# A second attention layer with every value tile split in two and one idle TensorE product behind each score product

## The chip, the cores and the metric

The kernel runs on the 8 cores of one Trainium2 chip, two dies of four cores. Each core computes half of the output columns of one of four batches; both cores of a batch run all of the attention, and no core talks to another. The time is that of the slowest core in device microseconds, so lower is better.

## What is computed

Two layers of a gated block on x of shape (4, 512, 256) with a context of the same shape. Each adds a gated attention and then a gated feed-forward part. The change is in the second layer's attention, all in fp32:

```python
Q = (query @ Wq.T + bq).reshape(B, SQ, H, Dh).transpose(0, 2, 1, 3)
K = (key_value @ Wk.T + bk).reshape(B, SKV, H, Dh).transpose(0, 2, 1, 3)
V = (key_value @ Wv.T + bv).reshape(B, SKV, H, Dh).transpose(0, 2, 1, 3)
scores = jnp.einsum('bhqd,bhkd->bhqk', Q, K) / scale
weights = jax.nn.softmax(scores, axis=-1)
attn = jnp.einsum('bhqk,bhkd->bhqd', weights, V)
attn = attn.transpose(0, 2, 1, 3).reshape(B, SQ, H * Dh)
return attn @ Wo.T + bo
```

With 16 heads of 16 columns and 512 queries and keys. The first layer's attention has a relative bias and is followed by a feed-forward part; the second is followed by a mixture of experts.

## The kernel before

The program is four stages one after the other: `attention_layer(0)`, `ffn_layer`, `attention_layer(1)`, `expert_layer`. Within a stage each engine (TensorE as `pe`, ScalarE as `act`, VectorE as `dve`, GpSimd as `pool`, the DMA queue as `sp`) runs a list of its own, in the order written, and waits on semaphores.

An attention layer goes over 16 heads `c`, each with four tiles `j` of 128 keys by 512 queries. Per tile:

- TensorE makes the scores (`scores`, L594) in one of two PSUM banks, `sbank[n % 2]`, for which the exponential of the tile two back must be done. ScalarE takes the exponential into `prob` (L746), in fp32.
- A split tile: `prob` is used as a bf16 half, read in place from its upper 16 bits, and a remainder in fp16, `remn = prob - high`. The remainder is made on DVE (`remainder`, L875) or on GpSimd (L1051). Then TensorE makes eight small products per tile, four pairs of L629 and L631, against values that are split in three bf16 parts.
- A full tile (`is_whole`): no remainder is made, and TensorE makes four products in fp32 (L625) of `prob` with fp32 values `v32`. Which tiles these are stands in `WHOLE[layer]` (by `kt`), from head `WHOLE_FROM[layer]` up to head 11: in the second layer tiles 1 and 3 of heads 2 to 11.
- The value products of a tile come six tiles behind its scores (`LAG`).

The softmax's maximum per query is computed exactly and ahead: in even `j` of head `c`, TensorE makes two products of keys and queries (L579, one step) for head `c + 4`, and DVE reduces them (L856). Two banks are used in turn, so the products of a step wait for the reduce two steps before. GpSimd negates and cuts the maxima of two heads (L1032 to L1040), TensorE turns them (L637), ScalarE copies them (L758) and a DMA puts them beside the queries, from where the score product subtracts them.

`on_dve` and `on_pool` deal out the remainders of split tiles. In the second layer of before a head of 2 to 11 has two: tile 2 on GpSimd, and tile 0 on DVE in even heads, on GpSimd in odd ones. Heads 12 to 15 have four, three on DVE and one on GpSimd. After every four heads, sums and a division put their outputs together (GpSimd L357, L361; DVE L366, L376).

`k.fill(pe, bank, n)` (L1565) makes n idle products, 512 columns in bf16 of the identity, whose results nobody reads; the program has several such stretches between its stages and ahead of the loop.

Of the kernel before, what the change touches and what calls it, by code (L numbers as in the profile page):

```python
# [26 lines left out]
H = 16  # L27
DH = D // H
NT = S // P
# [31 lines left out]
LAG = 6  # L61
RING = 2 * NT
SHIFT = 8.0
WHOLE = ((3,), (1, 3))
NWHOLE = 2
WHOLE_FROM = (0, 2)
PAIRS = H // 2
NSLAB = 7
# [33 lines left out]
def heads(ap):  # L102
    return ap.rearrange("p (h d) -> p h d", h=H)
# [22 lines left out]
class Projection:  # L126
# [175 lines left out]
    def act_values(self, act, layer, n, bank):  # L302
# [7 lines left out]
        for t in range(2 * n, 2 * n + 2):  # L310
            if t in WHOLE[layer]:
                act.activation(self.k.v32[:, WHOLE[layer].index(t), :, 1:1 + DH], heads(bank[:, t % 2 * D:t % 2 * D + D]),
                               ACT.Copy)
# [65 lines left out]
def attention_layer(k, a, layer):  # L379
# [4 lines left out]
    biased = layer == 0  # L384

    max0, tile0, pair0, head0 = layer * 2 * H, layer * TILES, layer * PAIRS, layer * H
    max_made, max_taken, scores_made, exp_done, pv_done, out_taken = (
        k.max_made, k.max_taken, k.scores_made, k.exp_done, k.pv_done, k.out_taken)
# [14 lines left out]
    def is_whole(d, kt):  # L403
        return kt in WHOLE[layer] and WHOLE_FROM[layer] <= d < H - AHEAD

    def on_dve(d, kt):

        if is_whole(d, kt):
            return False
        if d >= H - AHEAD:  # L410
            return kt != 1
        if is_whole(d, 1):
            return kt == 0 and d % 2 == 0
        if is_whole(d, 3):
            return kt == 0
        return kt == 0 or kt == 2 and d % 2 == 0
# [4 lines left out]
    def place(d, kt, dve):  # L421

        done, mine = (k.dve_tiles, on_dve) if dve else (k.pool_tiles, on_pool)
        return done[layer] + sum(mine(u, t) for u in range(d + 1) for t in range(NT) if (u, t) <= (d, kt))
# [14 lines left out]
    def steps(c, j):  # L439


        if c == 0:
            return (FIRST_STEPS + j,) if FIRST_STEPS + j < 2 * AHEAD + 2 else ()
        return (2 * (c + AHEAD) + j // 2,) if j % 2 == 0 and c + AHEAD < H else ()

    def negates(c):

        return c >= 0 and c % 2 == 0 and c + 2 < H
# [5 lines left out]
    with ExitStack() as local:  # L454
# [22 lines left out]
        sbank = [local.enter_context(nc.psum_tensor(f"a{layer}_sb{i}", [P, S], F32)) for i in range(2)]  # L477
# [10 lines left out]
        def hi(buf, kt, qt):  # L488

            return high[:, buf, kt, 2 * qt * P + 1:2 * (qt + 1) * P:2]  # L490

        with nc.Block() as block:
# [76 lines left out]
            def _(pe):  # L569
                def maxima(d, g):  # L570

                    step = 2 * d + g
                    if g == 0:
                        pr.pe_wait_stacks(pe, layer, d)
                    if step >= 2:
                        pe.wait_ge(max_taken, max0 + step - 1)
                    for m in range(2):
                        t = 2 * g + m
                        mm = pe.matmul(mbank[step % 2][:, m, :], k.qs[0:KROWS, d, t * P:t * P + P], k.ks[0:KROWS, d, :],  # L579
                                       start=True, stop=True)  # L580
                    mm.then_inc(max_made, 1)

                def scores(d, kt):

                    n = d * NT + kt
                    if biased and n == 0:
                        pe.wait_ge(keys_in, 16)
                    if kt == 0 and d % 2 == 0:
                        pe.wait_ge(neg_in[d // 2 % 2], (layer * PAIRS // 2 + d // 4 + 1) * 16)
                    if biased and kt == 0:  # L590
                        pe.wait_ge(slab_in[d % NSLAB], (d // NSLAB + 1) * 32)
                    if n >= 2:
                        pe.wait_ge(exp_done, tile0 + n - 1)
                    mm = pe.matmul(sbank[n % 2][:, :], k.ks[0:KALL, d, kt * P:kt * P + P], k.qs[0:KALL, d, :],  # L594
                                   start=True, stop=True)
                    if biased:

                        x0, cols = (NT - 1 - kt) * P, min(NT, kt + 2) * P
                        pe.matmul(sbank[n % 2][:, 0:cols], k.anti[:, :], slabh[:, d % NSLAB, x0:x0 + cols].bitcast(F32R),  # L599
                                  start=False, stop=True, skip_group_check=True)  # L600
                        mm = pe.matmul(sbank[n % 2][:, 0:cols], k.antih[:, :], slabl[:, d % NSLAB, x0:x0 + cols],  # L601
                                       start=False, stop=True, skip_group_check=True)
                    mm.then_inc(scores_made, 1)

                def values(d, kt):
                    buf = d % 2
                    whole = is_whole(d, kt)
                    if whole:
                        pe.wait_ge(exp_done, tile0 + d * NT + kt + 1)
                    elif on_dve(d, kt):  # L610
                        pe.wait_ge(lo_dve, place(d, kt, True))
                    else:
                        pe.wait_ge(lo_pool, place(d, kt, False))
                    if kt == 0:
                        if d >= 2:
                            pe.wait_ge(out_taken, head0 + d - 1)
                        if d % 2 == 0 and d + 2 < H:
                            pe.wait_ge(neg_copied, pair0 + d // 2 + 2)
                        if biased and d < 2:
                            pr.wait_spread_out(pe, layer, QUERY, 3)  # L620
                        if d == 0:
                            pe.wait_ge(pr.v_low, (layer + 1) * NT)
                            pe.wait_ge(k.v_ones, 2)
                    for qt in range(NT if whole else 0):
                        mm = pe.matmul(obank[buf][:, qt * 64:qt * 64 + 1 + DH], prob[:, buf, kt, qt * P:qt * P + P],  # L625
                                       k.v32[:, WHOLE[layer].index(kt), d, :], start=False, stop=kt == NT - 1,
                                       skip_group_check=True)
                    for qt in range(0 if whole else NT):
                        pe.matmul(obank[buf][:, qt * 64:qt * 64 + VW], hi(buf, kt, qt), k.v[:, kt, d, :],  # L629
                                  start=kt == 0 and qt == 0, stop=False, skip_group_check=True)  # L630
                        mm = pe.matmul(obank[buf][:, qt * 64:qt * 64 + VLO], remn[:, buf, kt, qt * P:qt * P + P],  # L631
                                       k.v[:, kt, d, 0:VLO], start=False, stop=kt == NT - 1, skip_group_check=True)
                    mm.then_inc(pv_done, 1)

                def turn_neg(p):
                    pe.wait_ge(neg_cut, 3 * (pair0 + p + 1))
                    pe.transpose(turn_bank(p), neg[:, p % 2, :, :].rearrange("p n t -> p (n t)"), k.identb[:, :])\  # L637
                        .then_inc(neg_turned, 1)

                def first_maxima(*steps_made):  # L640
                    for step in steps_made:
                        maxima(step // 2, step % 2)

                def spread(w, p):
                    pr.pe_spread(pe, layer, w, p, near_banks[w, p])
# [65 lines left out]
                for c in range(H + 2):  # L711
                    for j in range(NT):
                        if c < H:
                            scores(c, j)
                        for step in steps(c, j) if c < H else ():
                            maxima(step // 2, step % 2)
                        d, kt = divmod(c * NT + j - LAG, NT)
                        if 0 <= d < H:
                            values(d, kt)
                        if biased and c == 0:  # L720
                            pr.wait_spread_out(pe, layer, *NEXT_SPREADS[j])
                            spread(*NEXT_SPREADS[j + 1])
                        if j == 0 and negates(c - 1):
                            if c >= 3:
                                pe.wait_ge(out_taken, head0 + c - 2)
                            elif biased:
                                pr.wait_spread_out(pe, layer, QUERY, 3)
                            turn_neg((c - 1) // 2 + 1)
# [823 lines left out]
def flamingo_kernel(nc, a, out):  # L1552
    with ExitStack() as ctx:
# [42 lines left out]
        k.v = k.sb("v", [P, NT, H, VW], BF16)  # L1596
        k.v32 = k.sb("v32", [P, NWHOLE, H, 1 + DH])
        k.dve_tiles, k.pool_tiles = [0], [0]
# [105 lines left out]
```

## Time and profile before

| | us |
| --- | --- |
| median of 3 runs (308.06 to 320.54) | 308.14 |
| the profiled execution | 305.62 |
| its span, core 7 | 303.8 |
| spans of the 8 cores | 299.7 to 303.8 |

The profile is of one execution. "Busy" of an engine is the time in which one of its instructions ran; matmuls are pipelined, so that the pace of TensorE is read from starts, not from durations. TensorE is busy for 88% of the span, DVE for 69%, ScalarE for 54%, GpSimd for 49%. The clock in a window is the share of full speed that TensorE was granted: 1.00 is 2.4 GHz, 0.50 is 1.2 GHz. In [] behind a group is the idle time before it and what ended it. The second attention layer's loop runs from about 192 to 257 us on core 7.

### The profile page before, as it was taken

How to read it: one execution, taken by the hardware profiler on the slowest of the kernel's cores; microseconds unless marked ns; L12 is line 12 of the kernel's file. 1: busy time of each engine (PE TensorE's matmuls, PEld its weight loads, DVE VectorE, ACT ScalarE, POOL GpSimd, SP SyncE). 2: the span in 40 equal slices, each digit the busy share in tenths (PEclk: the TensorE clock that was granted, in tenths of full speed). 3: DMA queues.
4: the chain of work that ended last, by engine and by line, in shares of the span. 5: the costliest groups of instructions: out<-in, count | busy, mean ns of one | idle time of the engine just before them, and what ended most of it. 6: DMA issues, size and time to landing. Idle time of an engine off the chain costs nothing. (4 is left out here: it accounts for less than half of the span.)

```text
span 303.8 us, 5468 instructions; the slowest of 8 cores (299.7 to 303.8 us)
## 1 busy us (share of the span) xinstructions
PE 266.0 (88%) x2002; PEld 172.6 (57%) x2002; DVE 210.5 (69%) x435; ACT 163.6 (54%) x325; POOL 147.5 (49%) x191
## 2 busy tenths in 40 slices
PE   0795879999999998789799888699999998998895
PEld 0342444556666665457678433136777875647595
DVE  3469565776887979748999647897776758565203
ACT  3264565656656677266847262347777766143510
POOL 5735055544999789017448295264656653100000
PEclk9999899999999999799999999959999959999978
DMA  6699868686797710005000144420000000600000
GB/s 143 170 131 184 265 84 190 52 221 151 148 195 100 200 68 4 0 22 169 20 0 2 52 129 130 153 57 3 3 3 1 3 1 3 227 1 0 0 2 35
DMA packets 18039, 25.22 MB, mean 83 GB/s; under 512 B 1847, under 2 KB 13148, under 8 KB 17884
## 3 DMA queue, kind: packets, MB, share of 16 engines
q1 hardware_dynamic: 17724, 24.77, 35.4%
q8 instruction: 16, 0.26, 0.4%
q10 hardware_dynamic: 288, 0.10, 0.1%
q14 instruction: 11, 0.09, 0.1%
HBM read 20.12 MB, written 4.69 MB: 82 GB/s over the span
## 5 line engine op out<-in xcount | busy, mean ns | idle before, releaser
L746 ACT ACTIVATE prob<-a_sb 128x512 f32<-128x512 f32 x128 | 75.5, 597 | 44.7 <-PE a_sb L601 22.0
L1051 POOL TENSOR_TENSOR remn<-prob 128x512 f16<-128x512 f32 x52 | 58.1, 1123 | 40.0 <-ACT prob L746 39.6
L851 DVE CUSTOM_DVE_ANT_0 a_mb<-a_mb,a_slabh 128x512 f32<-128x512 f32 x64 | 42.9, 713 | 16.6 <-issue 16.5
L594 PE MATMUL a_sb<-qs,ks 98*128 98x512 bf16 x128 | 51.7, 406 | 3.0 <-ACT v L314 1.5
L856 DVE TENSOR_REDUCE a_mx<-a_mb 128x2 f32<-128x1024 f32 x32 | 38.5, 1220 | 11.6 <-PE a_mb L579 11.5
L579 PE MATMUL a_mb<-ks,qs 96*128 96x512 bf16 x128 | 40.8, 402 | 6.4 <-DVE ks L279 2.9
L875 DVE TENSOR_TENSOR remn<-prob 128x512 f16<-128x512 f32 x44 | 41.3, 954 | 6.0 <-ACT prob L746 5.9
L629 PE MATMUL a_ob<-v,prob 128*128 128x49 bf16 x384 | 33.4, 189 | 3.3 <-DVE remn L875 3.2
L625 PEld LDWEIGHTS a_ob<-v,prob 128*128 128x128 f32 x256 | 34.3, 196 | 0.6
L599 PE MATMUL a_sb<-a_slabh,anti 128*128 128x256 f32 (+1 forms) x64 | 34.5, 540 | 0.0
L629 PEld LDWEIGHTS a_ob<-v,prob 128*128 128x128 bf16 x384 | 28.5, 100 | 9.5 <-DVE remn L875 3.7
L631 PE MATMUL a_ob<-v,remn 128*128 128x33 bf16 x384 | 32.0, 181 | 0.0
L631 PEld LDWEIGHTS a_ob<-v,remn 128*128 128x128 f16 x384 | 25.2, 99 | 11.3 <-issue 3.6
L625 PE MATMUL a_ob<-v,prob 128*128 128x17 f32 x256 | 31.5, 256 | 0.0
L601 PE MATMUL a_sb<-a_slabl,antih 128*128 128x256 f16 (+1 forms) x64 | 22.4, 350 | 0.0
L579 PEld LDWEIGHTS a_mb<-ks,qs 96*128 96x128 bf16 x128 | 12.1, 101 | 17.4 <-issue 6.2
L594 PEld LDWEIGHTS a_sb<-qs,ks 98*128 98x128 bf16 x128 | 15.3, 120 | 6.5 <-ACT v L314 1.9
L177 POOL TENSOR_TENSOR prob<-prob,part 128x512 f32<-128x512 f32 x5 | 5.9, 1176 | 25.1 <-ACT part L171 19.4
L1569 PE MATMUL a_mb<-identb 128*128 128x512 bf16 x33 | 9.8, 437 | 9.4 <-POOL identb L1006 8.4
L1253 POOL TENSOR_TENSOR ff_hidp<-remn,ff_hidp 128x512 fp32r<-128x512 f32 x8 | 10.6, 1327 | 11.5 <-DVE remn L1222 11.5
L1131 PE MATMUL ff_yb<-w2p,ff_hidp 128*128 128x256 f32 x96 | 12.5, 284 | 2.3 <-ACT part L171 1.2
L601 PEld LDWEIGHTS a_sb<-a_slabl,antih 128*128 128x128 f16 x64 | 6.1, 96 | 13.7 <-issue 11.4
(243 smaller groups left out, 490.9 us busy)
## 6 DMA issues: line engine op xcount, KB each, us to landing
a_slabh<-bias_high SPq DMA_DIRECT2D x16, 320.0 KB, 6.3
a_slabl<-bias_low SPq DMA_DIRECT2D x16, 160.0 KB, 7.8
a_work<-in_L_ffn_W SPq DMA_DIRECT2D x8, 256.0 KB, 6.7
wt<-in_L_w SPq DMA_DIRECT2D x7, 256.0 KB, 6.4
key_stacks<-part SPq DMA_DIRECT2D x3, 384.0 KB, 2.6
qs<-query_stacks SPq DMA_DIRECT2D x2, 576.0 KB, 8.7
ks<-key_stacks SPq DMA_DIRECT2D x2, 576.0 KB, 9.0
qs<-in_L_ffn_w SPq DMA_DIRECT2D x1, 1024.0 KB
```

Of the source, the lines that this page charges most:

```text
L579: mm = pe.matmul(mbank[step % 2][:, m, :], k.qs[0:KROWS, d, t * P:t * P + P], k.ks[0:KROWS, d, :], start=True, stop=True)
L594: mm = pe.matmul(sbank[n % 2][:, :], k.ks[0:KALL, d, kt * P:kt * P + P], k.qs[0:KALL, d, :], start=True, stop=True)
L599: pe.matmul(sbank[n % 2][:, 0:cols], k.anti[:, :], slabh[:, d % NSLAB, x0:x0 + cols].bitcast(F32R), start=False, stop=True, skip_group_che ...
L601: mm = pe.matmul(sbank[n % 2][:, 0:cols], k.antih[:, :], slabl[:, d % NSLAB, x0:x0 + cols], start=False, stop=True, skip_group_check=True)
L625: mm = pe.matmul(obank[buf][:, qt * 64:qt * 64 + 1 + DH], prob[:, buf, kt, qt * P:qt * P + P], k.v32[:, WHOLE[layer].index(kt), d, :], sta ...
L629: pe.matmul(obank[buf][:, qt * 64:qt * 64 + VW], hi(buf, kt, qt), k.v[:, kt, d, :], start=kt == 0 and qt == 0, stop=False, skip_group_chec ...
L631: mm = pe.matmul(obank[buf][:, qt * 64:qt * 64 + VLO], remn[:, buf, kt, qt * P:qt * P + P], k.v[:, kt, d, 0:VLO], start=False, stop=kt == ...
L746: act.activation(prob[:, d % 2, kt, :], sbank[n % 2][:, :], ACT.Exp).then_inc(exp_done, 1)
L851: ins = dve.tensor_tensor_reduce(out=mbank[step % 2][:, m, :], in0=mbank[step % 2][:, m, :], in1=back, scale=1.0, scalar=LOWEST, op0=ALU.a ...
L856: dve.tensor_reduce(mx[:, p % 2, d % 2, 2 * g:2 * g + 2], mbank[step % 2][:, :, :], AX.X, ALU.max)\
L875: dve.tensor_tensor(remn[:, d % 2, kt, :], prob[:, d % 2, kt, :], high[:, d % 2, kt, 1::2], ALU.subtract).then_inc(lo_dve, 1)
L1051: pool.tensor_tensor(remn[:, c % 2, kt, :], prob[:, c % 2, kt, :], high[:, c % 2, kt, 1::2], ALU.subtract).then_inc(lo_pool, 1)
```

## The change

The second layer has no full fp32 tiles, so that `is_whole` is false in all of it and `on_dve` and `on_pool` deal out four remainders per head: tile 0, and tile 2 of even heads, to DVE; tiles 1 and 3, and tile 2 of odd heads, to GpSimd (heads 12 to 15 as before). The fp32 copy of the values of the second layer is no longer made (L312), and `v32` holds one tile in place of two. In TensorE's list of the second layer's loop an idle product of 512 columns follows the value products of each of the 64 steps, in the bank that the next score product will use, behind the wait that this score product has too.

```diff
-WHOLE = ((3,), (1, 3))
-NWHOLE = 2
+WHOLE = ((3,), ())
+NWHOLE = 1
 WHOLE_FROM = (0, 2)
...
+                def idle_product(n):
+
+                    if n + 1 >= 2:
+                        pe.wait_ge(exp_done, tile0 + n)
+                    k.fill(pe, sbank[(n + 1) % 2][:, :], 1)
...
                         d, kt = divmod(c * NT + j - LAG, NT)
                         if 0 <= d < H:
                             values(d, kt)
+                        if not biased and c < H:
+                            idle_product(c * NT + j)
                         if biased and c == 0:
```

## Rows read from the trace of the kernel before

**Rows 1.** The cores: span and mean granted clock, two of eight.

```profile
core 4: 303.4 us, clock 0.955
core 7: 303.8 us, clock 0.949
```

**Rows 2.** Exponentials and output copies of the second layer, core 4, then core 7.

```profile
L746 ACT ACTIVATE prob<-a_sb x64: 591/598/617, 193.5 to 252.1; 128x512 f32<-128x512 f32 x64
L750 ACT ACTIVATE oraw<-a_ob x16: 328/332/339, 206.5 to 255.7; 128x196 f32<-128x196 f32 x16
L746 ACT ACTIVATE prob<-a_sb x64: 591/597/616, 192.6 to 253.6; 128x512 f32<-128x512 f32 x64
L750 ACT ACTIVATE oraw<-a_ob x16: 327/332/342, 205.7 to 256.8; 128x196 f32<-128x196 f32 x16
```

**Rows 3.** Windows of core 7: length, busy times, granted clock, DMA share, GB/s.

```profile
200.00:204.00 4.00, 3.87 (x32) 1.88 (x32) 3.54 (x5) 2.10 (x4) 3.48 (x3) 0.50 0.03 5
208.00:240.00 32.00, 32.00 (x340) 25.05 (x339) 23.64 (x25) 22.85 (x47) 19.34 (x29) 1.00 0.01 3
244.00:248.00 4.00, 4.00 (x31) 2.99 (x31) 1.76 (x3) 2.04 (x5) 1.04 (x1) 0.51 0.01 1
```

**Rows 4.** TensorE's timeline in mid-loop: start, duration, line, operation, tiles.

```profile
218.68 0.38 PE L594 MATMUL a_sb<-qs,ks 98*128 98x512 bf16 x1
218.90 0.96 PE L625 MATMUL a_ob<-v,prob 128*128 128x17 f32 x8
219.71 0.38 PE L594 MATMUL a_sb<-qs,ks 98*128 98x512 bf16 x1
219.92 0.59 PE L579 MATMUL a_mb<-ks,qs 96*128 96x512 bf16 x2
220.36 0.19 PE L629 MATMUL a_ob<-v,prob 128*128 128x49 bf16 x1
...
220.56 0.38 PE L594 MATMUL a_sb<-qs,ks 98*128 98x512 bf16 x1
```

**Rows 5.** ScalarE's timeline: exponentials of one tile, two heads apart.

```profile
219.16 0.60 ACT L746 ACTIVATE prob<-a_sb 128x512 f32<-128x512 f32 x1 [0.25 <-PE a_sb L594]
...
226.92 0.60 ACT L746 ACTIVATE prob<-a_sb 128x512 f32<-128x512 f32 x1 [0.25 <-PE a_sb L594]
```

**Rows 6.** TensorE's timeline ahead of the loop and in its first heads.

```profile
187.21 1.46 PE L1569 MATMUL a_sb<-identb 128*128 128x512 bf16 x6
...
196.73 1.03 PE L579 MATMUL a_mb<-ks,qs 96*128 96x512 bf16 x2 [1.49 <-DVE a_mx L856]
...
202.59 1.06 PE L579 MATMUL a_mb<-ks,qs 96*128 96x512 bf16 x2
203.44 0.25 PE L629 MATMUL a_ob<-v,prob 128*128 128x49 bf16 x1
...
203.76 0.59 PE L594 MATMUL a_sb<-qs,ks 98*128 98x512 bf16 x1
```

**Rows 7.** DVE's timeline: remainders and reduces.

```profile
197.72 1.43 DVE L875 TENSOR_TENSOR remn<-prob 128x512 f16<-128x512 f32 x1
199.07 2.34 DVE L856 TENSOR_REDUCE a_mx<-a_mb 128x2 f32<-128x1024 f32 x2
...
207.52 1.23 DVE L856 TENSOR_REDUCE a_mx<-a_mb 128x2 f32<-128x1024 f32 x1 [0.35 <-PE a_mb L579]
...
219.82 0.68 DVE L875 TENSOR_TENSOR remn<-prob 128x512 f16<-128x512 f32 x1
...
240.11 1.23 DVE L856 TENSOR_REDUCE a_mx<-a_mb 128x2 f32<-128x1024 f32 x1 [0.90 <-PE a_mb L579]
```

**Rows 8.** GpSimd's timeline, the remainder beside DVE's at 197.72.

```profile
197.57 1.04 POOL L1051 TENSOR_TENSOR remn<-prob 128x512 f16<-128x512 f32 x1
```

**Rows 9.** Groups from 80 to 110 us (first layer): count, busy, mean ns.

```profile
L875 DVE TENSOR_TENSOR remn<-prob 128x512 f16<-128x512 f32 x7 | 7.1, 1012 | 0.6 <-ACT prob L746 0.6
...
L1051 POOL TENSOR_TENSOR remn<-prob 128x512 f16<-128x512 f32 x13 | 14.6, 1136 | 1.3 <-ACT prob L746 1.3
```

## The prediction, made before the result was known

> **What bounds the kernel now.** First the cores [rows 1]: the time is that of the slowest, 303.8 us for core 7, with core 4 only 0.4 behind it; the profiled execution took 305.6 in all, 1.8 more than its span, and the median of the runs shown is 308.14, another 2.5 more. Both halves of the change lie in the second layer's loop over heads, between the first and the last exponential. Core 4 takes 58.6 us for it and core 7 takes 61.0 [rows 2]. So there are two kinds of core here, and a gain on one kind alone is worth at most the 0.4 between them.
>
> The windows say what differs [rows 3]. In the middle of the loop TensorE is busy throughout at a granted clock of 1.00 (the 2.4 GHz level), while DVE and POOL have slack. Shortly after the loop's start, and on core 7 again at 244, the granted clock is 0.5 (1.2 GHz). The second dip explains core 7's longer loop. On core 4 it comes only when the loop is over, and there the rest of the kernel is longer instead: 303.4 - 255.7 = 47.7 us, against 303.8 - 256.8 = 47.0 on core 7 [rows 1, 2].
>
> The timeline gives TensorE's bill in the middle of the loop [rows 4]. A score product takes 0.22 from start to start, two maxima products 0.44, a split value tile (eight small products) 0.20, a full fp32 tile 0.81. For two heads: 8 x 0.22 + 8 x 0.22 + 4 x 0.81 + 4 x 0.20, plus 0.1 for one transpose, is 7.7. The exponentials show 226.92 - 219.16 = 7.76 for two heads [rows 5]. TensorE alone sets that pace.
>
> **The change part by part.** Full tiles go in heads 2 to 11 only, two each: WHOLE_FROM[1] is 2, and from head 12 on all are split already.
>
> *TensorE, fewer fp32 products.* Per two heads 4 x (0.81 - 0.20) = 2.44 less.
>
> *TensorE, idle products.* Five more of the same form ran in 1.46 - 0.38 = 1.08 (six take 1.46, one 0.38) [rows 4, 6], so 0.22 each at full clock, 8 x 0.22 = 1.76 per two heads. Their wait for the exponential is the one that the next score product has anyway. Net, TensorE needs 7.7 - 2.4 + 1.8 = 7.0 for two heads, 0.7 less than now.
>
> *DVE.* By `on_dve` it gets three remainders per two heads where it had one. A reduce costs 1.12 when the next follows at once (2.34 for two, of which the second runs 1.22), and a remainder 0.68 less the same overlap of about 0.1, so 0.60 [rows 7]. Two heads: 4 x 1.12 + 3 x 0.60 + 0.3 (half of a group's reciprocal and division) = 6.6. This is under TensorE's 7.0, but it assumes that POOL never stands in the way. POOL's remainder ran from 197.57 to 198.61; the DVE remainder that began at 197.72 took 1.43, and ended 0.54 after POOL's [rows 7, 8]. It had in effect waited. So each of DVE's three now carries a wait w, somewhere between 0 and 1.43 - 0.68 = 0.75. In the first layer, where POOL worked almost without pause, seven remainders averaged 1.01, so w = 0.33, and POOL's own thirteen averaged 1.14 instead of 1.04 [rows 9]. POOL in the new loop comes close to that load: now it is busy 19.34 of 32 us [rows 3], 4.7 of 7.76; two more tiles at 1.14 and 0.1 more on each of three others make 7.3. I take w = 0.33 for this reason: DVE needs 6.6 + 3 x 0.33 = 7.6, and 0.1 more for the divisions that meet POOL. That is 7.7, the old pace.
>
> *What queues behind it.* The maxima product of step s+2 waits for DVE's reduce of step s (`max_taken`), and behind it, in TensorE's order, stand the value products, the idle product and the next score, so a late DVE holds all of them. POOL's negation stands behind its two more remainders; it has one head before TensorE turns it and another before the scores want it from the DMA, and POOL's total stays under the pace. I cost it at nothing; if POOL fell behind by a head it would show as score products waiting for that DMA.
>
> From the reduce at 207.52 to the last at 240.11 are 17 of them, 8.5 heads, 32.6 us now [rows 7]. New: 17 x 1.12 + 13 x 0.60 + 1.2 = 28.0, with 13 x 0.33 = 4.3 and 0.2 it is 32.5. At w = 0 TensorE decides: 4.25 x 7.0 = 29.8. At w = 0.75 it is 38.0. So the middle of the loop gains 0.1, between a gain of 2.8 and a loss of 5.4.
>
> *The start.* Heads 0 to 2 are paced by DVE, then by TensorE at half clock: at 207.52 DVE had waited 0.35 for a maxima product [rows 7]. Should idle products hold the clock up, such waits go, while two more remainders come in. I take a gain of 0.3, between 0 and 1.0.
>
> *The end.* After the last maxima nothing is removed, and the idle product enters the chain of its score bank: exponential 0.60, 0.10 to the next product, idle 0.22, score to exponential 219.16 - 218.68 = 0.48 [rows 4, 5]. That is 1.40 for two tiles, 0.70 a tile, 16 tiles = 11.2. Core 7 takes 253.6 - 240.11 = 13.5 from its last reduce [rows 2, 7], of which about 1 precedes those tiles, so it gains some 1.3 to 2; core 4's loop, 2.4 shorter and without the dip, already runs at 0.70 and gains nothing. But its clock should not drop at the loop's end: the longer rest (0.7) and the last value products at half clock (0.3) come back, with 0.1 for a shorter DVE backlog. Core 4: 303.4 - 0.1 - 0.3 - 1.1 = 301.9. Core 7: 303.8 - 0.1 - 0.3 - 1.7 = 301.7. The slowest core falls by 1.9.
>
> *Edits at nothing.* Two scalar copies of values at the end of the feed-forward stage and half of a small DVE memset go. ScalarE stands idle after those copies, waiting for DVE; should POOL gain by them it is 0.5 at most.
>
> Sum: 305.6 - 1.9 = 303.7 against the profiled execution, 308.1 - 1.9 = **306.2** against the median.
>
> **The rivals.** (1) *DVE and POOL rarely meet*, and TensorE at 7.0 per two heads sets the pace. For it: the remainders of the middle of the loop all took 0.68 now; against it: POOL was idle for 40% of that window [rows 3]. Another 2.7, so 303.5; with 1 more from the start and 0.5 from the copies it just passes 2%.
>
> (2) *DVE waits for nearly each POOL operation*, since POOL's remainders stand back to back. At w = 0.75 it is 306.2 + 5.5 = 311.7. For it: the 1.43 and TensorE's own reliance on DVE; against it: the mean under the first layer's load. The Trainium skill (SBUF — State Buffer, "SBUF: two separate sides") has it as an exclusive lock held for the whole instruction, which the 1.43 agrees with.
>
> (3) *Slower: the half clock is not prevented but paid for.* The dip near 196 follows waits of TensorE for DVE, such as 1.49 us [rows 6], and the idle product stands behind that very wait, so it can't fill it. At half clock a product of 512 columns costs 0.43 (0.85 for two maxima, 202.59 to 203.44) and a value tile 0.32 [rows 6]. A tile is 0.43 score, 0.43 maxima on average, 0.32 values, 1.18 or 4.7 a head; the idle product adds 0.43 a tile, 1.7 a head. Two such heads give 306.2 + 3.4 = 309.6, and from nearly five on ((6.2 + 1.9) / 1.7) the kernel is over 2% slower. Were the clock low for all of the middle, it would be 14 per two heads and some 30 us. Against it: more products per us than now, and a clock of 1.00 wherever the loop is dense.
>
> The Trainium skill speaks against the change here: by TensorE: Matmul & The Clock Gate, "Seeing it yourself", three or more cores of a die with dense products bring the whole die to 13/16 of the clock. An estimate from that figure is 7.0 / 0.81 = 8.6 per two heads, 4 us more over the middle, about 310. The profile of before does not bear it out: 1.00 in the densest stretch.
>
> **How the numbers follow.** Forecast 50%, rival 1 20%, rival 2 17%, rival 3 (with a generally lower clock) 13%. Its own range for the forecast is 304 to 308.5. For 8 in 10, I leave out the top half of rival 1's best and the worst of rivals 2 and 3: 302 to 312. About 2%, 6.2 us, is what a measurement of this kernel can tell from no change. Faster than that takes rival 1 and every bound at its best, 0.10; slower takes a full w together with a dip, or rival 3 for five heads, 0.12; the rest, 0.78, is within.
>
> **What would show it.** Right: reduces in heads 3 to 11 almost without idle time before them, DVE remainders averaging about 1.0, two heads in 7.6 to 7.8, idle products of 0.22 pace, a clock of 1.00 from 240 to the loop's end on all cores. Rival 1: reduces waiting for maxima and remainders near 0.7. Rival 2: remainders over 1.3 and TensorE waiting for DVE. Rival 3: a clock of 0.5 past head 3. I would be wrong most of all if POOL became the pacemaker, as score or value products waiting for POOL's remainders would show.

## The result, and the profile after

The changed kernel takes 312.37 us, the median of four runs (311.98 to 314.58), against 308.1 us of before: a ratio of 1.0139 with a 95% interval of 1.0078 to 1.0200. It is slower, by 1.4%, less than the 2% bound. The forecast was 306.2 with a range of 302 to 312.

First the cores of the profiled execution (span, mean granted clock), which answer to [rows 1]:

```profile
core 0: 306.1 us, clock 0.953
core 1: 302.7 us, clock 0.966
core 2: 302.6 us, clock 0.977
core 3: 304.3 us, clock 0.978
core 4: 310.2 us, clock 0.967
core 5: 304.4 us, clock 0.978
core 6: 301.8 us, clock 0.970
core 7: 309.4 us, clock 0.961
```

Six cores lie between 301.8 and 306.1, two are at 309 and 310. Where they part shows in the output copies of the first layer (line L758 now), core 2 and then core 4, and in the exponentials of the second layer (L754), again core 2 and core 4:

```profile
L758 ACT ACTIVATE oraw<-a_ob x16: 330/332/337, 59.6 to 122.7; 128x196 f32<-128x196 f32 x16
L758 ACT ACTIVATE oraw<-a_ob x16: 329/333/337, 60.1 to 130.2; 128x196 f32<-128x196 f32 x16
L754 ACT ACTIVATE prob<-a_sb x64: 592/597/606, 190.9 to 252.5; 128x512 f32<-128x512 f32 x64
L754 ACT ACTIVATE prob<-a_sb x64: 592/597/605, 198.4 to 260.1; 128x512 f32<-128x512 f32 x64
```

So there are two parts. In the second layer's loop, which the change touches, both cores take 61.7 us from first to last exponential; before it was 58.6 on core 4 and 61.0 on core 7 [rows 2]. In the first layer's loop, which it doesn't touch, core 4 took 7 us more than core 2 between its first and last output copy. For core 4 the books close: its second loop began at 198.4 instead of 193.5, 4.9 later, and from there to the end it took 310.2 - 198.4 = 111.8 instead of 303.4 - 193.5 = 109.9, 1.9 more. That is 6.8 of 6.8.

The second layer's loop, by windows (length, busy times of TensorE, its weight loads, DVE, ScalarE, GpSimd, granted clock), core 4 of after, which answer to [rows 3]:

```profile
202.00:206.00 4.00, 2.77 (x11) 0.82 (x11) 4.00 (x4) 1.66 (x4) 1.72 (x5) 1.00 0.67 178
206.00:214.00 8.00, 7.65 (x96) 4.35 (x97) 8.00 (x9) 5.26 (x11) 5.94 (x9) 1.00 0.01 3
214.00:250.00 36.00, 32.59 (x407) 17.78 (x405) 36.00 (x35) 25.14 (x51) 32.49 (x39) 1.00 0.01 3
250.00:258.00 8.00, 6.83 (x100) 4.16 (x98) 6.50 (x10) 5.88 (x12) 7.43 (x9) 1.00 0.01 3
```

In the middle DVE is busy for 36.00 of 36 us and TensorE no longer throughout. On this core the bound has moved from TensorE to DVE, and the granted clock is 1.00 from the start of the loop to its end. What DVE does there, by groups of 214 to 250 us, which answer to [rows 9] of the first layer:

```profile
L1059 POOL TENSOR_TENSOR remn<-prob 128x512 f16<-128x512 f32 x23 | 27.3, 1211 | 2.6 <-ACT prob L754 2.5
...
L864 DVE TENSOR_REDUCE a_mx<-a_mb 128x2 f32<-128x1024 f32 x18 | 21.4, 1203 | 0.0
L883 DVE TENSOR_TENSOR remn<-prob 128x512 f16<-128x512 f32 x13 | 14.8, 1135 | 0.0
...
L376 DVE TENSOR_TENSOR co_out<-co_whole,co_rec 128x256 f32<-128x256 f32 x2 | 2.5, 1254 | 0.0
```

No group of DVE has idle time before it, and two have become long (the groups' third number, in ns): the remainder 1.14 us where [rows 7] has 0.68 in mid-loop, the division 1.25. The timeline shows what they met. DVE, then GpSimd:

```profile
213.65 1.21 DVE L864 TENSOR_REDUCE a_mx<-a_mb 128x2 f32<-128x1024 f32 x1
...
218.52 1.43 DVE L883 TENSOR_TENSOR remn<-prob 128x512 f16<-128x512 f32 x1
219.87 1.21 DVE L864 TENSOR_REDUCE a_mx<-a_mb 128x2 f32<-128x1024 f32 x1
221.01 0.67 DVE L883 TENSOR_TENSOR remn<-prob 128x512 f16<-128x512 f32 x1
...
229.14 1.25 DVE L376 TENSOR_TENSOR co_out<-co_whole,co_rec 128x256 f32<-128x256 f32 x1
...
249.26 1.21 DVE L864 TENSOR_REDUCE a_mx<-a_mb 128x2 f32<-128x1024 f32 x1
```

```profile
218.36 2.49 POOL L1059 TENSOR_TENSOR remn<-prob 128x512 f16<-128x512 f32 x2
221.50 3.52 POOL L1059 TENSOR_TENSOR remn<-prob 128x512 f16<-128x512 f32 x3 [0.65 <-ACT prob L754]
...
227.63 4.66 POOL L1059 TENSOR_TENSOR remn<-prob 128x512 f16<-128x512 f32 x4
```

At 218.52 GpSimd was at work since 218.36, and the remainder took 1.43. At 221.01 it was idle (it had waited 0.65 until 221.50), and the remainder took 0.67. The division at 229.14 met GpSimd's row of remainders and took 1.25.

From the reduce at 213.65 to the last at 249.26 it is 35.6 us, where [rows 7] had 32.6 and the prediction 32.5.

That is one of two ways in which the loop goes. Split at the first and the last of these 18 reduces, it takes on the eight cores (us):

| | to the first reduce | between them | from the last reduce | whole loop |
| --- | --- | --- | --- | --- |
| before, cores 0, 1, 3 to 6 | 14.2 to 14.4 | 32.6 | 11.6 | 58.4 to 58.6 |
| before, cores 2 and 7 | 14.7 to 14.9 | 32.6 | 13.5 | 60.9 |
| after, cores 2 to 5 and 7 | 15.2 | 35.6 | 10.8 | 61.7 |
| after, cores 0 and 1 | 14.4 | 33.7 | 14.2 | 62.2 |
| after, core 6 | 15.0 | 33.3 | 13.0 | 61.3 |

On cores 0 and 1 DVE waits for TensorE again in mid-loop, its remainders average 0.96, and GpSimd is as full as DVE. Window and DVE's groups of core 0, 208 to 240 us:

```profile
208.00:240.00 32.00, 29.70 (x369) 16.89 (x368) 30.46 (x34) 22.93 (x47) 30.10 (x37) 1.00 0.01 3
L864 DVE TENSOR_REDUCE a_mx<-a_mb 128x2 f32<-128x1024 f32 x17 | 20.5, 1209 | 1.5 <-PE a_mb L579 1.4
L883 DVE TENSOR_TENSOR remn<-prob 128x512 f16<-128x512 f32 x13 | 12.5, 964 | 0.0
```

There GpSimd's negation of the maxima is late instead, and TensorE waits for it ahead of three of its transposes (L637), for 4.1 us in all; on core 4 it does so once. Total, times and longest wait in the loop, core 0, then core 4:

```profile
PE a_ob L637 <- POOL a_neg L1048: 4.1, 3, 1.8
PE a_ob L637 <- POOL a_neg L1048: 1.1, 1, 1.1
```

Before the change no transpose in the loop waits for GpSimd. The three cores with the long waits are those whose granted clock fell shortly after the loop's start (to between 0.57 and 0.74 in a stretch of 4 us); the other five stayed at 1.00.

### The profile page after: what moved, and what is told of

The parts are those of the page before. It is cut to its first block and busy times, and to the rows that moved or that the text cites. A ratio compares the mean times of both kernels' runs of the same rounds, so it can differ in the third digit from the quotient of the medians.

```text
span 310.2 us, 5614 instructions; the slowest of 8 cores (301.8 to 310.2 us)
## 1 busy us (share of the span) xinstructions
PE 265.4 (86%) x2066; PEld 163.0 (53%) x2066; DVE 221.3 (71%) x445; ACT 164.1 (53%) x323; POOL 161.9 (52%) x201
## 5 line engine op out<-in xcount | busy, mean ns | idle before, releaser
L754 ACT ACTIVATE prob<-a_sb 128x512 f32<-128x512 f32 x128 | 76.0, 596 | 48.4 <-PE a_sb L601 28.2
L1059 POOL TENSOR_TENSOR remn<-prob 128x512 f16<-128x512 f32 x62 | 72.4, 1180 | 32.6 <-ACT prob L754 32.1
L883 DVE TENSOR_TENSOR remn<-prob 128x512 f16<-128x512 f32 x54 | 52.9, 999 | 3.2 <-ACT prob L754 3.2
L594 PE MATMUL a_sb<-qs,ks 98*128 98x512 bf16 x128 | 49.3, 385 | 5.9 <-DMA qs<-a_negT 4.3
L629 PE MATMUL a_ob<-v,prob 128*128 128x49 bf16 x464 | 39.1, 185 | 3.6 <-DVE remn L883 3.5
L629 PEld LDWEIGHTS a_ob<-v,prob 128*128 128x128 bf16 x464 | 33.8, 98 | 13.5 <-DVE remn L883 4.5
L631 PE MATMUL a_ob<-v,remn 128*128 128x33 bf16 x464 | 37.8, 178 | 0.0
L599 PE MATMUL a_sb<-a_slabh,anti 128*128 128x256 f32 (+1 forms) x64 | 35.6, 556 | 0.0
L631 PEld LDWEIGHTS a_ob<-v,remn 128*128 128x128 f16 x464 | 29.1, 97 | 12.1 <-issue 0.6
L1577 PE MATMUL a_sb<-identb 128*128 128x512 bf16 x76 | 27.5, 378 | 0.0
L177 POOL TENSOR_TENSOR prob<-prob,part 128x512 f32<-128x512 f32 x5 | 5.9, 1178 | 24.8 <-ACT part L171 19.1
L594 PEld LDWEIGHTS a_sb<-qs,ks 98*128 98x128 bf16 x128 | 13.5, 105 | 9.4 <-DMA qs<-a_negT 4.0
L601 PEld LDWEIGHTS a_sb<-a_slabl,antih 128*128 128x128 f16 x64 | 6.2, 97 | 14.4 <-issue 12.1
L1139 PEld LDWEIGHTS ff_yb<-w2p,ff_hidp 128*128 128x128 f32 x96 | 11.6, 188 | 3.6 <-issue 2.2
```

The source lines that it names most:

```text
L754: act.activation(prob[:, d % 2, kt, :], sbank[n % 2][:, :], ACT.Exp).then_inc(exp_done, 1)
L883: dve.tensor_tensor(remn[:, d % 2, kt, :], prob[:, d % 2, kt, :], high[:, d % 2, kt, 1::2], ALU.subtract).then_inc(lo_dve, 1)
L1059: pool.tensor_tensor(remn[:, c % 2, kt, :], prob[:, c % 2, kt, :], high[:, c % 2, kt, 1::2], ALU.subtract).then_inc(lo_pool, 1)
L1577: pe.matmul(bank, k.identb[:, :], k.identb[:, :].unsqueeze(1).to_broadcast([P, S // P, P]), start=True, stop=True)
```

## The experiments

The second layer's loop is measured from its first to its last exponential, the first layer's from its first exponential to its last output copy, some 4 us more. A ratio is to the kernel before, by its runs beside. Edits are shown against the changed kernel. Where a run is called the kernel before, its `WHOLE` and `NWHOLE` are those of before too, as shown once for idle_only.

**split_only.** The change without its idle products:

```diff
-                        if not biased and c < H:
-                            idle_product(c * NT + j)
```

> The changed kernel without its idle products: all tiles of the second layer split, TensorE's list otherwise as before. Theory L (DVE paces heads 2 to 11, because its three remainders per two heads and its divisions wait for GpSimd's operations): TensorE has slack, so taking 1.76 us of products per two heads away moves nothing there; two heads stay at about 8.3 us, DVE's remainders at about 1.1, and first to last exponential at about 61 to 62 us, but for dips of the clock, which may come back. Theory I (the idle products are what costs): two heads fall to below 7 us and the loop to some 56.

312.24 us, ratio 1.0143 (1.0045 to 1.0241). The second loop is 60.6 to 61.8 on seven cores and 63.6 on one; with idle products it was 61.3 to 62.2. So all of the change's loss is there without idle products; theory I falls. Two heads take 7.8 to 7.9 us between the 18 reduces on those seven cores, and not the 8.3 of theory L, which names only half of the reason. The windows of mid-loop, core 0, then core 1, and TensorE's waits for the negation on the same cores:

```profile
214.00:246.00 32.00, 25.92 (x299) 14.57 (x300) 28.74 (x32) 19.49 (x42) 30.61 (x36) 0.76 0.01 2
214.00:246.00 32.00, 22.39 (x306) 13.69 (x306) 29.91 (x32) 19.95 (x44) 30.39 (x36) 0.92 0.01 2
PE a_ob L637 <- POOL a_neg L1046: 4.5, 3, 1.9
PE a_ob L637 <- POOL a_neg L1046: 6.6, 3, 2.7
```

DVE is idle for 2 to 3 of 32 us, its remainders average 0.97 on core 0, and GpSimd is the fullest engine on both. The granted clock is 0.76 on one core and 0.92 on the other, and their loops are 61.4 and 61.3 us: TensorE has slack at either clock, so the lower clock is not what the loop pays for here.

**idle_only.** The kernel before, with the idle products alone:

```diff
-WHOLE = ((3,), ())
-NWHOLE = 1
+WHOLE = ((3,), (1, 3))
+NWHOLE = 2
```

> The kernel before with only the idle products added. TensorE sets the pace of before at 7.76 us for two heads. Theory L and theory I agree on the middle: 7.76 + 8 x 0.22 = 9.5, so 4.25 pairs cost 7.4 more, the loop is 58.6 + 7.4 = 66 us on cores that had no dip in it, less up to 1 where the clock no longer dips at its start; the whole kernel about 314 to 316. What it tells: that an idle product costs its 0.22 in full where TensorE is the bound. A rival, that idle products fill only gaps, would have 59 us.

321.43 us, ratio 1.0459 (1.0388 to 1.0530), the loop 67.6 to 68.4. Where TensorE is the bound, idle products are paid in full: from the first to the last of the 18 reduces it is 39.8 to 40.1 us where it was 32.6, some 7.4 for 34 of them, or 0.22 each. After the last reduce it is 14.0 where cores without a dip had 11.6, which the expectation did not have. The clock was 1.00 in the whole middle, and brought nothing there, since it was 1.00 before as well.

**short_pool.** GpSimd's remainders of heads 2 to 11 cover 8 of 512 columns, so part of the output is not computed; DVE's list is that of the change:

```diff
+                            cut = 8 if not biased and 2 <= c < H - AHEAD else S
-                            pool.tensor_tensor(remn[:, c % 2, kt, :], prob[:, c % 2, kt, :],
-                                               high[:, c % 2, kt, 1::2], ALU.subtract).then_inc(lo_pool, 1)
+                            pool.tensor_tensor(remn[:, c % 2, kt, 0:cut], prob[:, c % 2, kt, 0:cut],
+                                               high[:, c % 2, kt, 1:2 * cut:2], ALU.subtract).then_inc(lo_pool, 1)
```

> The changed kernel, in which GpSimd's remainders of heads 2 to 11 of the second layer cover 8 of 512 columns, so part of the computation is left out; DVE's list is untouched. Theory L: DVE's remainders there fall from 1.14 to about 0.68 us and the divisions from 1.25 to 0.45, DVE needs 6.6 for two heads, TensorE with 7.0 takes over the pace, and the loop is 61.7 - 4.25 x 1.3 = about 56 us. Rival D (DVE is too slow by itself, whatever GpSimd does): remainders stay above 1 us and two heads at 8.3. Rival P (GpSimd's own lateness paces): the loop falls too, but DVE's remainders stay long.

307.4 us in one run. The loop is 55.9 to 56.7 us on all cores, 5.3 less. Groups of core 0, 210 to 240 us:

```profile
L864 DVE TENSOR_REDUCE a_mx<-a_mb 128x2 f32<-128x1024 f32 x15 | 18.2, 1211 | 1.4 <-PE a_mb L579 1.1
...
L883 DVE TENSOR_TENSOR remn<-prob 128x512 f16<-128x512 f32 x15 | 10.6, 710 | 1.1 <-ACT prob L754 1.1
...
L1060 POOL TENSOR_TENSOR remn<-prob 128x8 f16<-128x8 f32 x20 | 6.4, 322 | 15.1 <-ACT prob L754 15.1
```

DVE has the same list and its remainders are at 0.71; it waits for TensorE's maxima products again, as before the change. Rival D falls: the same list of DVE is fast enough when GpSimd's operations are short, so GpSimd's work beside it is the cause. The run doesn't separate theory L from rival P, though, since short operations take away both DVE's waits and GpSimd's own lateness. The traces of the change have both: DVE without idle time on core 4, a late negation on cores 0, 1 and 6.

**less_dve.** Tile 2 of even heads goes to GpSimd, all is computed:

```diff
-        return kt == 0 or kt == 2 and d % 2 == 0
+        return kt == 0 or kt == 2 and d % 2 == 0 and (biased or d < 2)
```

> The changed kernel with tile 2 of even heads 2 to 10 given to GpSimd: two heads have two remainders on DVE and six on GpSimd, all is computed. Theory L with the waits as measured (0.45 a remainder, 0.8 a division): DVE needs 4 x 1.13 + 2 x 1.05 + 0.7 = 7.3 for two heads, but GpSimd 6 x 1.1 + 0.85 + 0.8 = 8.2, so the pace stays at 8.2 to 8.3 with GpSimd as its maker, and the loop at 61 to 62 us. Rival D (DVE alone is the bound): 7.3 and a loop of 57.5.

The loop is 63.0 to 63.2 on six cores, 64.2 and 66.1 on the two others, 314.3 us in one run. Core 1, 214 to 246 us:

```profile
214.00:246.00 32.00, 27.93 (x340) 15.80 (x339) 24.95 (x27) 20.55 (x42) 31.09 (x37) 0.95 0.01 2
```

DVE has slack again (24.95), and GpSimd, 31.09 of 32, is the bound, with a loop 1 to 2 us longer than expected. So of the two ways of dealing that were tried, one fills both engines and the other GpSimd; others were not tried, nor ScalarE.

**double_idle.** Two idle products in place of one:

```diff
-                    k.fill(pe, sbank[(n + 1) % 2][:, :], 1)
+                    k.fill(pe, sbank[(n + 1) % 2][:, :], 2)
```

> The changed kernel with two idle products behind each score product, 8 x 0.22 more for two heads. Theory L: TensorE's 7.0 becomes 8.7, just over DVE's 8.4, so the loop grows from 61.7 by 4.25 x 0.4 = 1.7 in the middle and by 16 x 0.11 to 16 x 0.2 at the end, where the idle product is in the chain of the score bank: 65 to 67 us. Theory I (idle products cost in full): 61.7 + 64 x 0.22 = 75.8 us.

318.4 us in one run. The loop is 66.6 on every core, within the 65 to 67 of theory L. Core 2, mid-loop:

```profile
208.00:240.00 32.00, 32.00 (x357) 17.24 (x353) 27.42 (x30) 20.09 (x40) 26.50 (x35) 1.00 0.01 3
```

TensorE is the bound again. 64 more products cost 4.9 us and not 14: about a third of a second set is paid, the rest lies in time that TensorE spent waiting.

**idle_ends.** The kernel before with idle products in heads 0, 1 and 12 to 15:

```diff
-                        if not biased and c < H:
+                        if not biased and c < H and (c < 2 or c >= H - AHEAD):
```

> The kernel before with idle products only in heads 0, 1 and 12 to 15 of the second layer. If the clock's dips are what they cure: granted clock of 1.00 from head 12 to the loop's end, at the start dips gone or shorter, loop 58.6 less up to 1 at the start, 57.5 to 58.5 on all cores and none at 60.9, the rest of the kernel 47.0 instead of 47.7. If the products cost more than the clock gives back: a loop of 59 to 61 us on all cores.

The clock does what was expected, 1.00 from head 12 to the loop's end on all cores and dips at the start gone or shorter. The time doesn't: the loop is 59.4 to 60.0 us on all eight cores, better than the 61.0 of a core whose clock fell within the loop, at 244 us, and 0.8 to 1.4 worse than the 58.6 of the others. The products are paid after the last reduce: 13.5 us where those others had 11.6. The rest of the kernel, expected at 47.0, is 47.0 on three cores and 48.7 on five. 307.72 us in one run shows no change.

**one_full.** One full tile per head in place of two or none, no idle products:

```diff
-WHOLE = ((3,), ())
+WHOLE = ((3,), (3,))
-                        if not biased and c < H:
-                            idle_product(c * NT + j)
```

> Tile 3 of heads 2 to 11 stays a full fp32 tile, tile 1 is split, no idle products. TensorE then needs 7.7 - 1.2 = 6.5 for two heads, DVE 4 x 1.12 + 2 x 0.6 + 0.3 = 6.0 and two waits for GpSimd of 0.3 to 0.5, so 6.7 to 7.0. Theory L: two heads in about 6.9 us where before has 7.76, the loop 58.6 - 4.25 x 0.85 = 55 us, the kernel about 304 to 305. A rival by which GpSimd's load alone (4 tiles) makes DVE wait as in the changed kernel gives 7.5 and no gain that can be measured.

The loop is 56.1 to 58.1 us, about 2 under before and 1 to 3 over the 55 expected. DVE's remainders average 1.00 from 215 to 245 us on core 0, so the waits for GpSimd are nearly those of the change, but there are two of them for two heads and not three. The kernel as a whole takes 307.32 us in ten runs, ratio 0.9999 (0.9950 to 1.0048). The expected total of 304 to 305 was missed too, and the gain in the loop is not seen in it.

**one_full_ends.** The same, with the idle products of idle_ends:

```diff
-WHOLE = ((3,), ())
+WHOLE = ((3,), (3,))
-                        if not biased and c < H:
+                        if not biased and c < H and (c < 2 or c >= H - AHEAD):
```

> Tile 3 of heads 2 to 11 full in fp32, tile 1 split, idle products in heads 0, 1 and 12 to 15 only. Theory L: the middle as in the kernel with one full tile, 56.1 to 58.1 us for the loop, of which the dip at the loop's end (clock 0.68 to 0.86 there) goes: 55.5 to 56.5 on every core, the rest at 47.0. By the slowest of cores that is 2 to 3 us under before, unless stalls of the first layer, which have nothing to do with it, cover it: 304 to 306 us.

The loop is 55.8 to 57.6, and the whole 307.2 us, ratio 1.0010 (0.9956 to 1.0063). Five cores have spans of 296.3 to 299.3; core 7, with 86.6 in the first layer's loop, has 305.3. Here the first layer picks the slowest of the eight cores.

**neg_act_one_full and neg_act.** What makes the first layer uneven? In the changed kernel core 4 has these waits from 40 to 132 us, and core 2 has none for a DMA there:

```profile
PEld a_sb L594 <- DMA qs<-a_negT: 3.7, 2, 2.7
PE a_sb L594 <- DMA qs<-a_negT: 3.5, 2, 2.6
```

The DMA of the negated maxima is late. Its place in the DMA queue's list was behind loads, some of which were slow to issue (core 4: start, duration; with them the copy that the DMA waits for and the score product that waits for the DMA):

```profile
79.24 2.84 SPq L499 DMA_DIRECT2D a_slabl<-bias_low  x1
82.12 1.48 SPq L556 DMA_DIRECT2D a_work<-in_L_ffn_W  x1
83.65 0.62 SPq L505 DMA_DIRECT2D qs<-a_negT  x1
82.81 0.27 ACT L766 ACTIVATE a_negT<-a_ob 16x128 bf16<-16x128 bf16 x1
89.04 0.39 PE L594 MATMUL a_sb<-qs,ks 98*128 98x512 bf16 x1 [2.60 <-DMA qs<-a_negT]
```

The list held it back by 0.6 us (83.08 to 83.65), though; from issue to the score product it was 5.4. To see what the place in the list is worth, it was issued from ScalarE's queue in the first layer, with and without the second layer of one_full_ends (neg_act is the kernel before otherwise):

```diff
                     act.activation(negT[:, p % 2, :], turn_bank(p), ACT.Copy).then_inc(neg_copied, 1)
+                    if biased and p:
+                        act.wait_ge(neg_copied, pair0 + p + 1)
+                        act.dma_start(k.qs[KROWS:KALL, 2 * p:2 * p + 2, :], negT[:, p % 2, :]).then_inc(neg_in[p % 2], 16)
...
-                    if negates(c):
+                    if negates(c) and not biased:
                         store_neg(c // 2 + 1)
```

> The kernel before; in the first layer alone the DMA of the negated maxima is issued from ScalarE's queue, right behind the copy that it waits for, in place of the DMA queue's list, where it stands behind loads of biases and weights. Theory S (what makes the first layer's loop 81 us on some cores and up to 88 on others is that this DMA comes late behind those loads): all cores at 81 to 82 us, the slowest core's span near 300 to 301 us, the kernel about 302 to 304 us, 1 to 2% under before. Rival (the loads themselves are late, biases that DVE and TensorE wait for): single cores still at 83 to 88 us and no change.

> That DMA from ScalarE's queue and the second layer with one full tile and idle products at its ends. Theory S and theory L together: first layer's loop 81 to 82 us on all cores, the second's 56 to 57.5, the slowest core near 298 us, the kernel about 300 us, 2.5% under before. By the rival of theory S it is 305 to 307.

It went the other way. neg_act_one_full takes 321.1 us, ratio 1.0397 (1.0267 to 1.0527), with the first layer's loop between 85 and 97 us. Core 5, 45 to 145 us:

```profile
PE a_sb L594 <- DMA qs<-a_negT: 8.2, 4, 3.5
```

neg_act took 316.3 to 328.7 us, median 327.61, where the kernel before had a median of 309.21 beside it; no ratio is given for it, and its profiled execution is not read here. Theory S falls, and the trace says why. One of these DMAs on core 5, with the loads around it:

```profile
61.97 0.32 SPq L499 DMA_DIRECT2D a_slabh<-bias_high  x1
62.33 1.35 SPq L499 DMA_DIRECT2D a_slabl<-bias_low  x1
63.42 0.27 ACT L766 ACTIVATE a_negT<-a_ob 16x128 bf16<-16x128 bf16 x1
63.71 0.66 ACTq L769 DMA_DIRECT2D qs<-a_negT  x1
63.72 1.04 SPq L556 DMA_DIRECT2D a_work<-in_L_ffn_W  x1
70.50 0.39 PE L594 MATMUL a_sb<-qs,ks 98*128 98x512 bf16 x1 [3.45 <-DMA qs<-a_negT]
```

It is issued at once behind its copy, and still the product that needs it starts 6.8 us later: the time lies between issue and landing. The loads of the bias, which in the old list came behind this DMA (at 63.27 behind 62.60 on core 4 of the changed kernel), are here issued ahead of it. A reading that fits is that the old list, by waiting for `neg_copied` ahead of further loads, had held them back, and that the small DMA now meets more of them. This was not tested by itself.

**loads_moved.** one_full_ends with two loads of the first layer elsewhere:

```diff
-                        if c == 5:
+                        if c == 14:
                             sp.dma_start(mu[:, :, :], a["L1_ffn_mu"]).then_inc(k.mu_bv_in, 16)
                             sp.dma_start(k.bv[0:1, :], a["bv"]).then_inc(k.mu_bv_in, 16)
-                        if c == 2:
+                        if c == 1:
                             sp.dma_start(k.vectors[:, :, :].rearrange("p n d -> p (n d)"),
```

> One full tile per head and idle products at the ends in the second layer, and two loads of the first layer moved: the 640 KB of vectors from head 2 to head 1, the 256 KB of mu and the 1 KB of bv from head 5 to head 14. The runs so far show the first layer's loop at 81.2 us on cores where no score product waits for the DMA of the negated maxima, and 86 to 88 where one does, by 2.5 to 3 us, between 60 and 90 us. If these two loads are what that DMA queues with: 81 to 83 us on all cores, the slowest core near 298 to 300 us, the kernel 301 to 303. If any load will do: still 5 to 7 us more on one or two cores, 306 to 308.

304.35 us in five runs, ratio 0.9887 (0.9805 to 0.9970): faster than the kernel before beyond the interval, and the only version here that is. The first layer's loop is 81 to 83.5 on seven cores, and 86.2 on core 3; the DMA of the negated maxima is still waited for on three cores, for 1.6 to 2.1 us. Whether moving the loads made this difference is not shown: the profiled execution of before, with nothing moved, has 81.2 to 83.1, and the interval of the ratio overlaps that of one_full_ends.

## Why the prediction was wrong, step by step

**The step that failed** on five of the eight cores, the slowest among them, is DVE's sum, in its term w and in the divisions. The mechanism was named: a DVE remainder that meets an operation of GpSimd waits for it. Its size came from the first layer of core 7, 1.01 us a remainder and w = 0.33. It measured 1.14, w = 0.45, and the two divisions, for which the sum had 0.2 together, took 1.25 each, 0.8 over their 0.4 to 0.5. By terms, from start to start, 13 remainders came to 13.8 us instead of 12.1, reciprocals and divisions to 2.7 instead of 1.4, the 17 reduces to 19.1 instead of 19.0: the 35.6 measured, against 32.5. The first layer differs in that DVE had one remainder per head and stood idle at other times, while in the new loop both engines are full; that this is why w is larger was not tested. Rival 2 (311.7, with w = 0.75) had the right sign and a w that was too large. That its number lies near 312.37 is luck, since 4.9 us of the slowest core's time arose in the first layer.

**A second step failed, GpSimd's negation put at nothing.** On cores 0, 1 and 6 TensorE waited for it by 4.1 to 4.3 us in all, and not at a score product that waits for the DMA, as the prediction would have it show, but earlier, at the transpose. w was no larger than forecast on cores 0 and 1 (remainders of 0.96), the middle took 33.7 instead of 32.5, and the loop came out at 62.2 all the same, as it took 14.2 us behind the last reduce instead of 12. On core 4 the negation cost one wait of 1.1 us. Without the idle products the waits are longer, 4.0 to 6.8 us on the eight cores. The prediction says "I would be wrong most of all if POOL became the pacemaker"; on these three cores GpSimd sets the pace together with DVE.

**TensorE's sum** was right: 7.0 us for two heads, with idle products of 0.22. short_pool, where TensorE binds, has 29.8 to 30.6 us for the 8.5 heads between the reduces, against the 29.8 of the sum, and a loop near the 56 worked out from it; idle_only has the full price. That one set of idle products lies in waits is what split_only shows beside the change.

**The clock** was right in its effect and wrong in its worth. It was 1.00 to the end of the loop on six cores, and the rest of the kernel was 47.0 instead of 47.7 there, as forecast; on cores 0 and 1 it fell to about 0.75 behind TensorE's wait of 1.8 us for the negation, and the rest was 48.6. The loop's start, though, gained nothing: from the first exponential to the reduce of 213.65 it is 15.2 us, where core 7 had 14.9 [rows 2, 7] and core 4 had 14.3; the forecast had 0.3 less. Rival 3 did not come; its dip at the start was gone or short. (In its sum for a clock that is low throughout, 4.7 and 1.7 a head make 12.8 for two heads and not 14, so some 25 us and not 30; nothing rests on it.) No granted clock of the middle lay below 1.00 in the changed kernel on any core. The 13/16 that the prediction took from the Trainium skill (TensorE: Matmul & The Clock Gate, "Seeing it yourself") for three or more cores of a die with dense products did not show here, and the measurement decides.

**The end**: from the last reduce to the last exponential it is 260.1 - 249.3 = 10.8 us on core 4, with some 12 forecast, and 11.6 on that core before. What an idle product costs there is not one number: the same stretch is 11.7 in short_pool, but 14.0 in idle_only and 13.5 in idle_ends.

**The whole**: from first exponential to the end core 4 takes 1.9 us more, where the forecast had the slowest core 1.9 less. The interval of the ratio is 2.4 to 6.2 us more. What lies above 1.9 in the profiled execution, 4.9 us on core 4, was there before its second loop began; core 7 has the same. It isn't the change's code, and spans of 306 to 308 us occur among executions of the kernel before as well. Whether the change makes it more frequent was not settled: split_only, with the same 312 us, has it on two cores too, and one_full shows 305.3 to 311.4 over ten runs. That the prediction took the profiled execution of before, in which the first layer's loop was 83.1 us at most, as the frame of its sum is an omission of its own: it could not give the spread of the slowest of eight.

## What to carry to other kernels

When work is moved from a bound engine to two others that read the same memory, add not only their own times but the time in which they exclude each other, on both of them, and follow what each of them has to deliver late: here it was the reduces of one on some cores and the negation of the other on the rest, with nearly the same loss. A wait measured under a lighter load was too small here (0.33 taken, 0.45 found on the slowest core). An idle product that holds the clock has a price of its own where TensorE is the bound: at the two ends of the loop it came to 0.8 to 1.4 us more on cores whose clock had not fallen within the loop, and to about 1 us less on a core whose clock had. And for a kernel timed by the slowest of several cores, compare stage by stage and core by core: a gain of 2 us in one loop was invisible in the total.

## What was not expected

That a DMA of a few KB, issued at once from a queue of its own, can be later than one behind large loads in the same list: the wait for the negated maxima grew from 3.5 us on the worst core of the changed kernel to 8.2 in neg_act_one_full. That the split version without idle products has a granted clock between 0.75 and 0.93 in mid-loop, where less work is on TensorE and it waits more, and that the time of the loop stayed the same. And that cores with the same program went two ways, some with a full DVE and some with a late GpSimd. What decides it is not shown; the runs show only that the clock had fallen early on the latter.
